# Second attention: how the row maxima are turned, when the V products run, and loops written out

### What is the reference?

```python
q = _conv1x1(Wq, query).reshape(B_, H, D, Lq)        # query (8, 256, 512), H = 16, D = 16
k = _conv1x1(Wk, context)
v = _conv1x1(Wv, context)
...
attn = jnp.einsum('bhdi,bhdj->bhij', q, k) * scale   # 512 x 512 scores for each head
attn = jax.nn.softmax(attn, axis=-1)
out = jnp.einsum('bhij,bhdj->bhdi', attn, v).reshape(B_, Cq, Lq)
return _conv1x1(Wo, out) + bo[None, :, None] + query
```

### What does the change do?

- Stage M is a 32 x 32-block transpose on VectorE (`mx` to `mxT`), in place of four transposes on TensorE and a copy with scale -1 on ScalarE. So that the turned maxima come out in the order of the queries, S takes every fourth query as its weights (`q:L:KT` in place of `q*P:(q+1)*P`). The sign goes into the fixed row, -1.0 in place of 1.0. Four DMAs a unit carry the maxima in place of two. The identity matrix in attention1 is gone.
- AV runs in two visits a unit, of two key tiles each: tiles 0 and 1 after step 11, tiles 2 and 3 after step 3 of the next unit. Before, it stood after steps 7, 11, 15 and 3.
- S runs 12 steps ahead and not 10; M stands right after the last S of its unit (after step 3) and not after step 9.
- The middle turns of attention0, mlp and attention1 are written out in place of a hardware loop. In attention1 the whole order is one list (`WALK`), and waits are on constants.

```diff
@@ attention0, mlp
-            with eng.Fori(1, TURNS - 1) as t:
+            for t in range(1, TURNS - 1):
                 stage_of(t, turn)
...
-            with eng.Fori(1, PAIRS - 1) as t:
+            for t in range(1, PAIRS - 1):
@@ attention1
-    AHEAD = 10
+    AHEAD = 12
...
-        mrow = sb("mrow", [HPG, L], F32R)
-        mx = sb("mx", [P, 2, KT, HPG])
-        ident = sb("ident", [P, P])
+        mx = sb("mx", [P, 2, KT, ROWS])
+        mxT = sb("mxT", [P, 2, ROWS, KT])
...
+        def step(u):
+            g, b, even = u % GROUPS, u // GROUPS, u % 2 == 0
+            out = [("RL", b - 1, 0)] * (g == 0 and b > 0)
             for i in range(NST):
+                out += [("ST", u, i)]
+                s, part = u + 1 + (i + AHEAD) // NST, (i + AHEAD) % NST
+                if s < UNITS:
+                    out += [("S", s, part)]
+                    out += [("M", s, 0)] * (part == NST - 1)
...
-                if i == 3 and before:
-                    out += [("AV", lu - 1, KT - 1)]
+                if i == 3 and u > 0:
+                    out += [("AV", u - 1, KT - 2), ("AV", u - 1, KT - 1)]
...
-                if i in (7, 11, 15):
-                    out += [("AV", lu, i // HPG - 1)]
+                if i == 11:
+                    out += [("AV", u, 0), ("AV", u, 1)]
...
-                if i == 9 and lu + 1 < units:
-                    out += [("M", lu + 1, 0)]
@@ TensorE
-                        mm = pe.matmul(psum[:, bank + x % 2, :], QKS[rows, slot, pair, q * P:(q + 1) * P],
+                    mm = pe.matmul(psum[:, bank + x % 2, :], QKS[rows, slot, pair, q:L:KT],
...
-                        for q in range(KT):
-                            mm = pe.transpose(psum[0:HPG, bank, q * P:(q + 1) * P], mx[:, v % 2, q, :],
-                                              ident[:, :])
@@ ScalarE
-                        act.activation(mrow[:, :], psum[0:HPG, c.piece % ST_BANKS, :], ACT.Copy,
-                                       scale=-1.0).then_inc(ring_done, 1)
@@ VectorE
-                dve.memset(QKS[:, slot, :, L:2 * L].bitcast(F32), 1.0).then_inc(fixed_rows, 1)
+                dve.memset(QKS[:, slot, :, L:2 * L].bitcast(F32), -1.0).then_inc(fixed_rows, 1)
...
+                if kind == "M":
+                    dve.wait_ge(gen_released, end)
+                    if v >= 2:
+                        dve.wait_ge(max_loaded, 16 * HPG * (v - 1))
+                    dve.transpose(mxT[:, v % 2, :, :].rearrange("p r t -> p t r"), mx[:, v % 2, :, :]).then_inc(turned, 1)
@@ DMA queue
-                        for a in range(2):
-                            row = HALF * a + STACKED
-                            sp.dma_start(QKS[row:row + 1, v % RING, :, 0:L].bitcast(F32),
-                                         mrow[2 * (1 - a):2 * (1 - a) + 2, :].bitcast(F32)).then_inc(max_loaded, 16)
+                    for head in range(HPG):
+                        a, pair = 1 - head // PAIRS, head % PAIRS
+                        row = HALF * a + STACKED
+                        sp.dma_start(QKS[row:row + 1, v % RING, pair, 0:L].bitcast(F32),
+                                     mxT[head:P:ROWS, v % 2, :, :]).then_inc(max_loaded, 16)
```

More of the change, by code:

```diff
@@ L956, in attention1 @@
     OBANK = 7
-    AHEAD = 10
+    AHEAD = 12
+    STACK = 16 * 3 * 2
     with ExitStack() as ctx:
@@ new lines, in step @@
+        def step(u):
+            g, b, even = u % GROUPS, u // GROUPS, u % 2 == 0
+            out = [("RL", b - 1, 0)] * (g == 0 and b > 0)
+            for i in range(NST):
+                out += [("ST", u, i)]
[3 more added lines that the diff above has]
+                    out += [("M", s, 0)] * (part == NST - 1)
+                if i == 2 and even and u + 3 < UNITS:
+                    out += [("STACK", u // 2 + 1, 1)]
+                if i == 3 and u > 0:
+                    out += [("AV", u - 1, KT - 2), ("AV", u - 1, KT - 1)]
+                if i == 4 and even and u >= 4:
+                    out += [("OC", u // 2 - 2, 0)]
+                if i == 11:
+                    out += [("AV", u, 0), ("AV", u, 1)]
+                if i == 5 and even and u + 4 < UNITS:
+                    out += [("Q", u // 2 + 2, 0)]
+                if i == 13 and even and u + 4 < UNITS:
+                    out += [("K", u // 2 + 2, 0), ("SPLIT", u // 2 + 2, 0)]
+                if i in (5, 13) and g == 1 and b + 1 < B:
@@ L1078, in step @@
-                if i == 9 and even:
-                    out += [("R", lu // 2 - 1, 0)] * before
+                if i == 9 and even and u >= 2:
+                    out += [("R", u // 2 - 1, 0)]
                 if i == 10 and not even:
[L1081 to L1084, removed]
-            return out
@@ L1087, in after @@
[L1087 to L1094, removed]
+                    out += [("STACK", (u + 3) // 2, 0)] * (u + 3 < UNITS)
+                    out += [("OH", u // 2 - 1, 0)] * (u >= 3)
+                if i == 15 and even and u >= 2:
+                    out += [("SC", u // 2 - 1, 0)]
@@ L1095, in counted @@
+            return out
+        LAST = UNITS // 2 - 1
+        TAIL = [("AV", UNITS - 1, KT - 2), ("AV", UNITS - 1, KT - 1), ("OC", LAST - 1, 0), ("R", LAST, 0), ("RL", B - 1, 0),
+                ("SC", LAST, 0), ("OH", LAST, 0), ("OC", LAST, 0), ("OUT", B - 1, 0), ("OUT", B - 1, 1)]
+        def counted(stages):
+            out, ends, c = [], {}, Marks(0, 0)
             for kind, v, x in stages:
@@ L1100, in counted @@
                     end = ends.get((2 * v + x - RING, NST - 1))
+                if kind == "M":
+                    end = ends[v]
                 out.append((kind, v, x, c, end))
-                c = after(kind, x, c)
+                gen = kind in ("V", "OUT") or (kind == "S" and x % 2 == 1)
+                c = Marks(c.use + gen, c.piece + (kind in ("ST", "Q", "K")))
                 if kind == "ST":
                     ends[v, x] = c.piece
[L1105 to L1131, removed]
+                if kind == "S":
+                    ends[v] = c.use
+            return out
+        WALK = counted(PROLOGUE + [s for u in range(UNITS) for s in step(u)] + TAIL)
         block = ctx.enter_context(nc.Block())
@@ L1240, in _, with ring_bank @@
-            pe.sem_inc(av_done, KT)
-            walk(pe, stages)
+            def ring_bank(c):
+                if c.piece >= ST_BANKS:
+                    pe.wait_ge(ring_done, c.piece - ST_BANKS + 1)
+                return c.piece % ST_BANKS
+            for kind, v, x, c, end in WALK:
+                if kind in ("Q", "K", "V") and x == 0:
+                    b = v if kind == "V" else v // 2
+                    pe.wait_ge(x_lo, 2 * b + (1 if kind == "Q" else 2))
+                    if v == 0:
+                        pe.wait_ge(w_lo, "QKV".index(kind) + 1)
+                if kind in ("Q", "K"):
+                    m = 0 if kind == "Q" else 1
+                    cs = slice((v % 2) * P, (v % 2 + 1) * P)
+                    bank = ring_bank(c)
+                    for ct in range(CT):
+                        mm = split_product(pe, psum[:, bank, :], W_hi[:, m, ct, cs], W_lo[:, m, ct, cs],
+                                           X_hi[:, m, ct, :], X_lo[:, m, ct, :], ct == 0, ct == CT - 1)
+                    mm.then_inc(ring_filled, 1)
+                if kind == "V":
+                    bank = claim(c)
+                    for k in range(2):
+                        ks = slice((2 * x + k) * P, (2 * x + k + 1) * P)
+                        for ct in range(CT):
+                            mm = split_product(pe, psum[:, bank, k * C:(k + 1) * C],
+                                               X_hi[:, 1, ct, ks], X_lo[:, 1, ct, ks],
+                                               W_hi[:, 2, ct, :], W_lo[:, 2, ct, :], ct == 0, ct == CT - 1)
+                    mm.then_inc(gen_filled, 1)
+                if kind == "S":
+                    slot, q, pair, a = v % RING, x // HPG, x // 2 % PAIRS, 1 - x % 2
+                    if x == 0:
+                        pe.wait_ge(stack_loaded[slot], (v // RING + 1) * STACK)
+                    bank = claim(c) if x % 2 == 0 else GEN[c.use % len(GEN)]
+                    rows = slice(a * HALF, a * HALF + STACKED)
+                    mm = pe.matmul(psum[:, bank + x % 2, :], QKS[rows, slot, pair, q:L:KT],
+                                   QKS[rows, slot, pair, L:2 * L], start=True, stop=True)
+                    if x % 2 == 1:
+                        mm.then_inc(gen_filled, 1)
+                if kind == "ST":
+                    slot, kt, pair, a = v % RING, x // HPG, x // 2 % PAIRS, x % 2
+                    if x == 0:
+                        pe.wait_ge(max_loaded, 16 * HPG * (v + 1))
+                    bank = ring_bank(c)
+                    rows = slice(a * HALF, a * HALF + STACKED + 1)
+                    pe.matmul(psum[:, bank, :], QKS[rows, slot, pair, L + kt * P:L + (kt + 1) * P],
```

(159 more changed lines are left out.)

284 lines of the change are left out of this document (24 added, 260 removed).

### Where does the old version spend its time?

One profiled execution on the slowest core, in us unless ns is written; L12 is line 12 of the kernel. 1 busy time (PEld: TensorE's weight loads), 2 busy tenths in 40 slices (PEclk: granted clock), 3 DMA queues, 4 the chain that ended last, 5 costly groups with the idle time before them and its releaser, 6 DMA issues. The chain is left out here.

```text
span 1563.3 us, 22857 instructions
## 1 busy us (share of the span) xinstructions
PE 1362.4 (87%) x7712; PEld 895.3 (57%) x7712; DVE 914.2 (58%) x1144; ACT 649.8 (42%) x1174; POOL 583.6 (37%) x576
## 2 busy tenths in 40 slices
PE   5898989989898984399999999957999998999993
PEld 3676766657676752287888888843444443444331
DVE  5487878787787866313232321146867767767750
ACT  3233333333333322234232322213766766766671
POOL 3143434333443424154100001043456646647533
PEclk9899999999999976599999999976999999999986
DMA  5433433333333320440202001027464564564521
GB/s 187 105 90 91 112 93 91 103 102 99 103 95 89 86 65 14 143 142 32 81 1 81 0 4 51 1 90 126 72 122 112 103 119 111 98 122 88 99 64 55
DMA packets 71473, 134.53 MB, mean 86 GB/s; under 512 B 17944, under 2 KB 23456, under 8 KB 71376
## 3 DMA queue, kind: packets, MB, share of 16 engines
q1 hardware_dynamic: 62864, 123.15, 32.7%
q0 software_dynamic: 8224, 9.52, 2.2%
q10 hardware_dynamic: 288, 0.59, 0.1%
HBM read 56.65 MB, written 13.21 MB: 45 GB/s over the span
## 5 line engine op out<-in xcount | busy, mean ns | idle before, releaser
L1298 DVE TENSOR_REDUCE a_mx<-ps 128x2 f32<-128x1024 f32 x256 | 309.0, 1223 | 118.1 <-PE ps L1196 118.1
L1260 ACT ACTIVATE a_PT<-ps 128x512 f32<-128x512 f32 x512 | 272.8, 595 | 109.7 <-PE ps L1216 105.6
L245 POOL TENSOR_TENSOR a_PT<-a_PT 128x256 f32<-128x256 f32 (+1 forms) x128 | 148.8, 1191 | 296.9 <-PE ps L353 296.9
L1216 PE MATMUL ps<-a_QKS 49*128 49x512 f32 x512 | 199.4, 465 | 18.7 <-ACT a_PT L1260 12.0
L1196 PE MATMUL ps<-a_QKS 48*128 48x512 f32 x512 | 197.3, 484 | 18.0 <-DMA a_QKS<-a_srcM 13.1
L842 DVE TENSOR_TENSOR m_g_lo<-m_g,m_g_hi 128x512 fp32r<-128x512 f32 x64 | 46.8, 732 | 266.2 <-ACT m_g_hi L788 265.6
L1216 PEld LDWEIGHTS ps<-a_QKS 49*128 49x128 f32 x512 | 83.6, 190 | 178.7 <-ACT a_PT L1260 132.9
L449 DVE TENSOR_REDUCE a_mx<-ps 128x1 f32<-128x512 f32 x256 | 163.3, 680 | 33.1 <-PE ps L306 32.9
L405 ACT ACTIVATE a_PT<-ps 128x512 f32<-128x512 f32 x256 | 137.8, 594 | 77.8 <-PE ps L333 76.0
L1226 PE MATMUL ps<-a_PT,a_V 128*32 128x512 f32 x1024 | 139.9, 619 | 0.2 <-ACT a_PT L1260 0.2
L784 ACT ACTIVATE m_g<-ps,m_b_col 128x512 f32<-128x512 f32 x64 | 44.1, 689 | 223.5 <-PE ps L36 223.5
(11 more groups left out here) (139 smaller groups left out, 2617.3 us busy)
## 6 DMA issues: line engine op xcount, KB each, us to landing
a_QKS<-a_srcM SPq DMA_DIRECT2D x128, 128.0 KB, 5.1
a_QKS<-a_srcA SPq DMA_DIRECT2D x126, 96.0 KB, 2.2
a_QKS<-a_srcB SPq DMA_DIRECT2D x126, 96.0 KB, 2.2
a_QKS<-a_srcC SPq DMA_DIRECT2D x126, 96.0 KB, 2.2
a_stage<-hT SPq DMA_DIRECT2D x32, 256.0 KB, 2.8
m_stage<-w SPq DMA_DIRECT2D x16, 512.0 KB, 4.8
a_QKS<-a_srcA SPq DMA_DIRECT2D x64, 128.0 KB, 4.6
a_recips<-recips_rows POOLq DMA_DIRECT2D x32, 256.0 KB, 3.9
```

Source lines behind the costliest of these rows:

```text
L245: eng.tensor_tensor(PT[:, head, 0:n], PT[:, head, 0:n], PT[:, head, n:2 * n], ALU.add).then_inc(step_sem, 1)
L1216: pe.matmul(psum[:, bank, :], QKS[rows, slot, pair, L + kt * P:L + (kt + 1) * P], QKS[rows, slot, pair, 0:L], start=True, stop=True).then_ ...
L1260: act.activation(PT[:, kt, 2 * a + pair, :], psum[:, c.piece % ST_BANKS, :], ACT.Exp, scale=SCALE).then_inc(ring_done, 1)
L1298: dve.tensor_reduce(mx[:, v % 2, q, pair:pair + 3:2], psum[:, bank:bank + 2, :], AX_X, ALU.max).then_inc(gen_released, 1)
```

### How fast was the old version?

| | |
|---|---|
| time, median of 3 runs | 1569.63 us (1568.73 to 1570.86) |
| profiled execution | 1565.07 us, span 1563.3 us |
| mean granted TensorE clock | 0.925 |
| TensorE matmul busy | 1362.4 us, 87% |
| VectorE busy | 914.2 us, 58% |
| ScalarE busy | 649.8 us, 42% |
| GpSimd busy | 583.6 us, 37% |

### Did it help?

The kernel now needs 2.1% more time.

The kernel after takes 1596.26 us (median of 4 runs, 1595.64 to 1598.23) against 1569.18 us (4 runs, 1560.26 to 1570.86). The ratio on record is 1.0209, 95% interval 1.0178 to 1.0241; the two medians alone give 1.0173. The forecast was 1563 us, faster; the kernel is 27 us slower by the medians, outside the range.

What follows compares the result with a forecast made beforehand. The prediction took TensorE to set the pace in the second attention: 1569.6 - 19 - 10 - 6 - 5 + 35 = 1565 us, leaned to 1563 because some new waits replace others; range 1542 to 1586 us.

Steps and rivals of the forecast that it cites:

- TensorE sets the pace: Second attention: TensorE busy 95.81 of 100 us between 1100 and 1200 us, VectorE 74.52, ScalarE 72.08; one step takes 0.33 us.
- The strided weights: S reading every fourth column: named risk of slower loading, 0.03 us on each of 512 steps, 15 us, giving about 1582 us.
- Transposes off TensorE: Second attention: four transposes of the maxima leave TensorE's path, 0.60 us in each of 32 units, saving 19 us.
- The long stretches: Steps 6 to 11 and 14 to 3 run unbroken, waiting on the three-bank ring; loss grows 1.1 us x 32 = 35 us.
- the merged visits: V products: each of 64 visits merged into another saves a tiling change and refill, 0.15 us, 10 us together.
- The wait for the maxima goes: ST's wait for the maxima's transfer, 6.4 us in all, should go, the turn standing 12 steps ahead instead of 6.
- Written-out loops: Loops written out may give 5 us at the turn boundaries.

### Why was the prediction wrong?

The kernel is slower for two reasons that add up, and both fall on TensorE, which sets the pace. Its own work grew, and it spent more time at half of its clock. Between the first and the last of ScalarE's 32 copies of O (one a unit) TensorE has 429.1 us of work at full clock, before 402.6; it loses 28.1 us to the clock, before 10.2; and its waits fell from 23.7 to 12.0 us. Together these are the 33 us that lie between the two profiled executions.

Three runs take the work apart. The undisturbed unit is 14.5 us long, before 13.7. With S on adjacent columns again it was 13.8 us; with four V visits also, 13.1 us; and the stride put alone into the kernel before made its 13.7 us into 14.4. So the transposes gave 0.6 us, the two visits took 0.65, and the strided weights took 0.7.

The clock is the other part. The stride alone in the kernel before gave it nearly the unit of the kernel after (14.4 us), and still it took 1575.45 us, 21 us less; its loss to the clock was 6.1 us. In the kernel after seven units lost 1.5 to 1.7 us each to the clock without a wait on record, and six did so with S 10 steps ahead again. In the three runs that undid either the stride or the two visits and kept the other, no such unit was found among the first 28. So this loss goes with the two together; what sets it off stays open.

The time did not follow the work one for one, because the transfers stand close behind. With the parts added one after another, from the kernel before to the kernel after, the prices by the medians were these:

| part | forecast, us | measured, us |
|---|---|---|
| loops written out | -5 | -8 |
| the turn on VectorE | -19 - 6 = -25 | +16 |
| two V visits in place of four | +35 - 10 = +25 | +10 |
| the strided weights of S | nothing in the sum | +10 |
| S 12 steps ahead with the early turn | in the -6 above | +2 |

Point by point:

- **TensorE sets the pace.** Right for an undisturbed unit, and not enough: transfers stand close behind. Undoing one part gave back at most 7 us. With S on adjacent columns again TensorE's work fell by 21 us, its waits rose by 13, and the kernel took 1588.81 us. With four V visits as well the undisturbed unit was 0.6 us shorter than before, and the kernel still took 1587.43 us, as TensorE stood up to 4.86 us waiting for S's stacked rows once a batch.
- **The strided weights, mis-sized and left out of the sum.** This step failed too. They were named only as the way in which the forecast could fail, at 0.03 us on each of 512 steps, 15 us (on the sum of 1565 us that makes 1580, not the 1582 given). The weight load takes 305 ns in the median for 183. The second step of a stretch starts 0.47 us after the first for 0.34, but a stretch of two steps grows only from 0.67 to 0.78 us and one of four from 1.70 to 1.82, so that the unit grows by 0.7 us: 22 us of TensorE time. The 15 us named as a risk were of the right order; the failure is that the sum had nothing for them. By itself, in the kernel before, the stride cost 9 us (1575.45 us), as 9 us of waits and 4 us of the loss to the clock went; beside the rest of the change, with the lead undone, it cost 10 (1584.27 to 1594.74). The Trainium skill, "SBUF — State Buffer", in the section "Door 1: The DMA port swizzle", has SBUF read in lines of 16 bytes with a penalty for each access that enters a new one. Every fourth fp32 value is 16 bytes on; the traces agree that such a read is slower, by 122 ns for 128 columns. No run tried another stride, so that the line of 16 bytes is the reason is not shown.
- **Transposes off TensorE, 19 us.** This is the step that failed most: time taken off TensorE was counted as time gained. The transposes did leave the unit (0.6 us, or 0.4 with written-out loops on both sides). But the kernel with the turn on VectorE and written-out loops took 1574.20 us, the one with the loops alone 1558.54. TensorE's work fell by 14 us, and its waits rose by 23: 13.7 us for stacked rows and 14.4 us for the maxima between 1090 and 1500 us, against 4.6 and 10.8. Two reasons fit, and no run tried them apart: a shorter unit arrives earlier at transfers that are no faster, and the maxima now take four DMAs, 2.1 us in the queue, where two took 1.2.
- **The long stretches, 35 us, and the merged visits, -10 us.** Right in mechanism and, in the unit, nearly in size. Six steps took 2.75 us without the stride, where 2.0 + 0.82 had been forecast, and a double visit 1.85 us for 2.00. Together they were put at 0.8 us a unit and are 0.65. In time they cost 10 us (1574.20 to 1584.27) and not 25, as 16 us of waits went with them.
- **The wait for the maxima goes, -6 us.** It fell from 6.4 to 2.9 us in the kernel after; but the same edit moved other transfers. With the earlier turn the DMA queue issues the input load just ahead of the stacked rows, and the reciprocals' broadcast lands after 7.3 us in place of 3.9. In the kernel after the long unit hides most of this (putting the order back gave 1594.74 us); where TensorE is faster it costs 13 us (1587.43 against 1574.20); and the new order alone, in the kernel before, gave 1596.49 us, up to a half of the loss because the transposes there wait for VectorE (14.0 us). The prediction did not look at what the queue would issue next.
- **Written-out loops, -5 us.** Right: -8 us when made alone (ratio 0.9949, 0.9924 to 0.9974).

The profile's busy share would have misled too: TensorE is busy 392.1 of the 400 us from 1100 to 1500 in the kernel after and 378.2 before, while its records there fell from 2274 to 2046, 27.4 units' worth to 25.9. The Trainium skill, "Perfetto Trace Analysis", "Identifying the Most-Contended Engine", warns that matmul busy time is no measure of how close a kernel is to its roofline; this trace agrees.

### What carries over to other kernels?

Compare the undisturbed period of the repeating unit, not only idle time: a second step that starts 0.47 us after the first, and not 0.34, leaves no wait in the trace. Price an access pattern on the engine that sets the pace before counting what its new layout saves elsewhere. Do not count work taken off the busiest engine as time gained before looking at what stands next behind it: where a unit is shortened, or a stage at which a DMA queue waits is moved, list what the queue will issue next and when each transfer is needed. A gain of 0.4 to 0.6 us a unit was lost here to rows and maxima that landed late.

### What did the runs show of the hardware?

- A weight load of 128 fp32 columns out of every fourth column took 305 ns in the median, out of adjacent ones 183 ns; beside a matmul on the other half of the rows the second step of a stretch started 0.47 us after the first, for 0.34. It was not hidden, but a stretch of two steps grew by no more (0.67 to 0.78 us) than one of four (1.70 to 1.82).
- TensorE's clock fell to half after waits (with the turn on VectorE and written-out loops, 0.78 and then 0.50 in the two windows of 4 us in and behind which a wait of 2.9 us for the maxima ended). It fell also in the kernel after where no wait is recorded, in the V visit that followed a long stretch of strided steps: 0.66 from 1229 to 1233 us, at 3.96 of 4 us busy. The visit took 3.47 us for 1.85.
- A 256 KB broadcast of the reciprocals landed after 3.7 to 3.9 us (median of 32) in the kernels with S 10 steps ahead, and after 6.5 to 7.6 us in those with S 12 steps ahead and the early turn, where one trace shows it issued 1.5 us behind the stacked rows.
- The middle turns written out in all three programs cost nothing in loading that a run could show, and gained 8 us.
